# W laid out transposed with its low-rank product added by VectorE, and tile 0's scores as products of 78 columns of their own

**Profiler page.** One profiled execution on the slowest core, in us unless ns is written; L12 is line 12 of the kernel. 1 busy time (PEld: TensorE's weight loads), 2 busy tenths in 40 slices (PEclk: granted clock), 3 DMA queues, 4 the chain that ended last, 5 costly groups with the idle time before them and its releaser, 6 DMA issues.

```text
span 301.1 us, 6508 instructions
## 1 busy us (share of the span) xinstructions
PE 294.9 (98%) x2072; PEld 282.1 (94%) x2072; DVE 230.4 (77%) x799; ACT 182.8 (61%) x538; POOL 223.9 (74%) x274
## 2 busy tenths in 40 slices
PE   7999999999999999999999999999999999999994
PEld 4899999999999999999999999999999999999994
DVE  3787778885887778788497787778777887788785
ACT  2775666563775666566465666567666755675652
POOL 4477877785687877777578877787788778877864
PEclk9999999999999999999999999999999999999999
DMA  7863765452785494465266578544445555444113
GB/s 202 336 196 138 244 211 210 144 189 90 257 273 208 155 262 172 168 210 211 86 184 200 210 244 295 199 147 157 168 177 211 210 208 183 149 163 165 47 70 139
DMA packets 16895, 56.39 MB, mean 187 GB/s; under 512 B 2135, under 2 KB 2407, under 8 KB 16862
## 3 DMA queue, kind: packets, MB, share of 16 engines
q1 hardware_dynamic: 16425, 55.19, 53.1%
q10 hardware_dynamic: 436, 0.80, 0.8%
HBM read 35.84 MB, written 16.78 MB: 175 GB/s over the span
## 4 chain that ended last, share of the span: by engine, by line
PE 95%; DMA 2%; DVE 1%; ACT 0%; ACTq 0%; POOLq 0%; issue 0%; DVEq 0%; POOL 0%
PE y_ps L633 68%; PE a_ps L692 10%; PE y_ps L701 10%; PE y_ps L672 2%; PE c_ps L623 2%; DMA low_out_sb<-in_low_out 2%; PE a_ps L640 1%; PE y_ps L644 1%; PE c_ps L633 1%; PE y_ps L779 0%; PE y_ps L783 0%; PE y_ps L775 0%; PE c_ps L614 0%; ACT squares L522 0%; DVE x L878 0%; DVE up_st L996 0%
## 5 line engine op out<-in xcount | busy, mean ns | idle before, releaser
L633 PE MATMUL y_ps<-wc,xT 128*128 128x256 f32 x1512 | 223.3, 301 | 0.0
L633 PEld LDWEIGHTS y_ps<-wc,xT 128*128 128x128 f32 x1512 | 209.4, 189 | 1.9
L406 POOL TENSOR_TENSOR x_bias<-x,bias_g 128x512 f32<-128x512 f32 x63 | 81.4, 1292 | 56.2 <-DVE x L878 56.2
L392 POOL TENSOR_TENSOR xT<-xt_raw,xT 128x512 fp32r<-128x512 f32 x64 | 83.0, 1298 | 0.1
L508 ACT ACTIVATE expd<-y_ps,neg_max,rs 128x77 f32<-128x77 f32 x63 | 26.2, 416 | 79.0 <-DVE neg_max L861 79.0
L419 POOL TENSOR_TENSOR rs<-stat_eps,half_neg 128x2 f32<-128x2 f32 (+1 forms) x66 | 45.6, 690 | 5.2
L922 DVE SCALAR_TENSOR_TENSOR o_sb<-y_ps,rs,x_bias 128x512 f32<-128x512 f32 x63 | 46.8, 743 | 0.2
L522 ACT ACTIVATE squares<-x,x_nmean 128x512 f32<-128x512 f32 x63 | 44.7, 710 | 1.9 <-DVE x_nmean L886 1.9
L701 PEld LDWEIGHTS y_ps<-stacks,pT 110*128 110x128 f32 x254 | 39.3, 190 | 5.5
L850 DVE BATCH_NORM_STATS2 bn<-x_sb 128x6 f32<-128x512 f32 x64 | 43.8, 684 | 0.0
L878 DVE SCALAR_TENSOR_TENSOR x<-a_ps,x_sb 128x512 f32<-128x512 f32 x63 | 42.6, 677 | 0.5 <-PE a_ps L692 0.4
(11 more groups left out here) (102 smaller groups left out, 193.2 us busy)
## 6 DMA issues: line engine op xcount, KB each, us to landing
x_sb<-in_x SPq DMA_DIRECT2D x32, 512.0 KB, 4.4
xt_raw<-in_xt SPq DMA_DIRECT2D x31, 512.0 KB, 5.3
out<-o_sb SPq DMA_DIRECT2D x31, 512.0 KB, 3.0
stacks<-v_hi SPq DMA_DIRECT2D x2, 308.0 KB
w_all<-in_w SPq DMA_DIRECT2D x2, 256.0 KB, 6.5
stacks<-v_hi SPq DMA_DIRECT2D x2, 252.0 KB
stacks<-v_lo SPq DMA_DIRECT2D x2, 252.0 KB
stacks<-v_hi SPq DMA_DIRECT2D x2, 192.0 KB
```

What stands on the lines that cost most here:

```text
L392: pool.tensor_tensor(xT[:, k % TRING, 1, :, :], xt_raw[:, k % XRING // UNIT, k % UNIT, :, :], xT[:, k % TRING, 0, :, :].bitcast(F32), ALU. ...
L406: pool.tensor_tensor(x1_bias[:, q, :], x1[:, j, :], bias_g[:, :], ALU.add).then_inc(x1b_ready, 1)
L633: mm = pe.matmul(y_half(k, h)[:, 0:n], xT[:, k % TRING, part, c, :], wc[:, c, w, h * H:h * H + n], start=(c == 0 and part == 0 and w == 0) ...
```

**Old kernel.**

| | before |
|---|---|
| time, median of 3 | 303.2 us (303.02 to 303.3) |
| the profiled execution | 302.94 us, span 301.1 us |
| TensorE (PE) busy | 294.9 us, 98% of the span |
| VectorE (DVE), GpSimd (POOL), ScalarE (ACT) busy | 230.4, 223.9, 182.8 us |
| granted TensorE clock | 1.00 |
| share of the chain that ended last | PE 95%, DMA 2%, DVE 1% |

**Reference program.**

```python
def xattn(h, ctx):                       # per batch
    p = softmax(einsum('bsd,bvd->bsv', h, ctx))
    return einsum('bsv,bvd->bsd', p, ctx)

def ffn(h):
    low = up_aux @ (lora_up @ (lora_down @ down_aux))
    return einsum('bsi,oi->bso', h, W) + b + einsum('bsi,oi->bso', h, low)

x = x + tanh(g_xattn) * xattn(layernorm(x), ctx)
x = x + tanh(g_ffn) * ffn(layernorm(x))
```

**Patch.** W comes from the host as chunks of its transpose, so TensorE transposes nothing; `low_rank` stands alone in PSUM, already multiplied by the gate, and VectorE adds the gated W to it in SBUF. ScalarE takes the high part of each sum, VectorE the low parts of chunks 0, 1 and 3, GpSimd that of chunk 2. Tile 0's scores are twelve products of 78 columns into a bank of their own, eight of them ahead of W's columns; tile 0's right half is then twelve products of 256 columns. The small factors are padded to 112 and 64 rows, the first context load takes 80 rows, and the loads of tile 0's transposed x and of W's chunk 3 change places in their queues. ScalarE makes the gate ahead of `up_st`.

```diff
     BY = 16
+    V_UP = -(-V // BY) * BY
     assert TB == 2 * HB and VP + R <= 96 and D == 512 and B == 4 and TAIL % BY == 0 and V <= PACK[2] <= PACK[1] <= P
...
         def scores(k):
+            if k == 0:
+                return c_ps[:, 0:V]
             return y_half(k, 1)[:, H:H + V]
 
...
+
+        def w_block(c):
+
+            return w_all[:, 2 + c * D:2 + (c + 1) * D]
...
             sp.dma_start(low_in_sb[:, :], low_in).then_inc(ld_in, 16)
             load_w(sp, 0)
+            sp.dma_start(xt_raw[:, 0, 0, :, :].rearrange("p c r -> p (c r)"), xt_in[0, :, 0:D]).then_inc(ld_first_xt, 16)
             load_w(sp, 2)
-            load_w(sp, 3)
...
                 if not real(t):
                     if real(t + 2):
                         x_lo(t + 2, k + 2)
+                    if t == -2:
+                        pool.wait_ge(w_hi_ok, 3)
+                        pool.tensor_tensor(wc[:, 2, 1, 0:D], w_block(2), wc[:, 2, 0, 0:D].bitcast(F32), ALU.subtract)\
+                            .then_inc(third_lo_ok, 1)
...
             pool.tensor_copy(xT[:, 0, 0, :, :], xt_raw[:, 0, 0, :, :]).then_inc(x0_hi, 1)
+            pool.wait_ge(ct_lo_ok, 1)
+            pool.tensor_copy(wc[:, :, 1, D:D + V], ct_part(0, 1)[:, :, 1:VP].bitcast(F32)).then_inc(c_cols_lo, 1)
             for k in (-2, -1):
                 step(k, k)
...
-            act.dma_start(c_rows[1:VP, :], ctx_in[0]).then_inc(ld_ctx, 16)
+            act.dma_start(c_rows[1:1 + V_UP, :], ctx_in.rearrange("b v d -> (b v) d")[0:V_UP, :]).then_inc(ld_ctx, 16)
             act.dma_start(low_out_sb[:, :], low_out).then_inc(ld_out, 16)
             load_w(act, 1)
-            act.dma_start(xt_raw[:, 0, 0, :, :].rearrange("p c r -> p (c r)"), xt_in[0, :, 0:D]).then_inc(ld_first_xt, 16)
+            load_w(act, 3)
...
-            act.wait_ge(low_mm, 2)
-            act.activation(up_st[:, :], up_bank(), ACT.Copy).then_inc(up_hi_ok, 1)
-            prep(0, TURN)
-            act.wait_ge(ct_hi_ok, 1)
-            act.activation(wc[:, :, 0, D:D + V], ct_part(0, 0)[:, :, 1:VP].bitcast(F32), ACT.Copy).then_inc(c_cols, 1)
             act.wait_ge(ld_w[0], 16)
             act.activation(tg[:, :], w_all[:, 0:2], ACT.Tanh).then_inc(tg_ok, 1)
             act.wait_ge(tg_ok, 1)
             act.activation(tg_row[:, :], tg[:, 0:1], ACT.Copy).then_inc(row_gate, 1)
+            act.wait_ge(low_mm, 2)
+            act.activation(up_st[:, :], up_bank(), ACT.Copy, scale=tg[0:LR, 1:2]).then_inc(up_hi_ok, 1)
+            prep(0, TURN)
+            act.wait_ge(ct_hi_ok, 1)
+            act.activation(wc[:, :, 0, D:D + V], ct_part(0, 0)[:, :, 1:VP].bitcast(F32), ACT.Copy).then_inc(c_cols, 1)
 
             for c in range(KC):
-                act.wait_ge(w_tr, c + 1)
-                act.activation(wc[:, c, 0, 0:D], w_bank(c), ACT.Copy, scale=tg[:, 1:2]).then_inc(w_hi_ok, 1)
+                act.wait_ge(w_sum_ok, c + 1)
+                act.activation(wc[:, c, 0, 0:D], w_block(c), ACT.Copy).then_inc(w_hi_ok, 1)
...
             def score_part(c, part, w):
-                return pe.matmul(y_half(0, 1)[:, 0:H + VP], xT[:, 0, part, c, :], wc[:, c, w, H:H + H + VP],
+                return pe.matmul(c_ps[:, 0:VP], xT[:, 0, part, c, :], wc[:, c, w, D:D + VP],
                                  start=(c == 0 and part == 0 and w == 0), stop=(c == KC - 1 and part == 1), skip_group_check=True)
 
+            def right_part(c, part, w):
+                return pe.matmul(y_half(0, 1)[:, 0:H], xT[:, 0, part, c, :], wc[:, c, w, H:2 * H],
+                                 start=(c == 0 and part == 0 and w == 0), stop=(c == KC - 1 and w == 1), skip_group_check=True)
+
             def first_scores():
 
                 pe.wait_ge(x0_hi, 1)
-                pe.wait_ge(c_cols, 2)
+                pe.wait_ge(c_cols, 1)
                 pe.wait_ge(ct_lo_ok, 1)
                 for c in range(KC):
+                    score_part(c, 0, 0)
+                pe.wait_ge(c_cols_lo, 1)
+                for c in range(KC):
+                    score_part(c, 0, 1)
+                for c in range(KC):
                     pe.wait_ge(w_hi_ok, c + 1)
-                    score_part(c, 0, 0)
+                    right_part(c, 0, 0)
                     cw_part(c, 0, 0)
                     cw_part(c, 1, 0)
+                    if c == 0:
+                        pe.wait_ge(xl_ready, 1)
+                        for i in range(KC):
+                            mm = score_part(i, 1, 0)
+                        mm.then_inc(s_ready, 1)
                 for c in range(KC):
-                    pe.wait_ge(w_lo_ok, c + 1)
-                    score_part(c, 0, 1)
-                pe.wait_ge(xl_ready, 1)
+                    right_part(c, 1, 0)
                 for c in range(KC):
-                    mm = score_part(c, 1, 0)
-                mm.then_inc(s_ready, 1)
+                    if c == 2:
+                        pe.wait_ge(third_lo_ok, 1)
+                    else:
+                        pe.wait_ge(w_lo_ok, min(c, 2) + 1)
+                    right_part(c, 0, 1)
                 for c in range(KC):
                     mm = cw_part(c, 0, 1)
                 mm.then_inc(cw_mm, 1)
...
-            def w_transposes(c):
-                pe.wait_ge(ld_w[c], 16)
-                for o in range(KC):
-                    pe.matmul(w_bank(c)[:, o * P:(o + 1) * P], w_part[:, c, o, :], ident[:, :],
-                              is_transpose=True, start=(o == 0), stop=False, skip_group_check=True)
-
             def low_rank(c):
-                pe.matmul(w_bank(c), dn_st[:, c * P:(c + 1) * P], up_st[:, :], start=False, stop=True,
-                          skip_group_check=True).then_inc(w_tr, 1)
+                pe.matmul(w_bank(c), dn_st[:, c * P:(c + 1) * P], up_st[:, :], start=True, stop=True).then_inc(low_rank_mm, 1)
 
             pe.wait_ge(ld_out, 16)
             pe.matmul(up_bank(), low_out_sb[:, 0:LR], low_out_sb[:, LR:LR + D], start=True, stop=True)\
                 .then_inc(low_mm, 1)
             prep(0, TURN)
-            w_transposes(0)
-            w_transposes(2)
             pe.wait_ge(dn_ok, 1)
             pe.wait_ge(up_ok, 1)
-            low_rank(0)
-            w_transposes(1)
-            low_rank(1)
-            low_rank(2)
-            w_transposes(3)
-            low_rank(3)
+            for c in range(KC):
+                low_rank(c)
             all_tiles(step, prep, T - 3)
             last_three()
...
             dve.wait_ge(up_hi_ok, 1)
-            dve.tensor_tensor(up_st[LQ:2 * LQ, :], up_bank()[LQ:2 * LQ, :], up_st[LQ:2 * LQ, :].bitcast(F32),
-                              ALU.subtract).then_inc(up_ok, 1)
+            dve.scalar_tensor_tensor(out=up_st[LQ:2 * LQ, :], in0=up_bank()[LQ:2 * LQ, :], scalar=tg[LQ:2 * LQ, 1:2],
+                                     in1=up_st[LQ:2 * LQ, :].bitcast(F32), op0=ALU.mult, op1=ALU.subtract).then_inc(up_ok, 1)
             prep(0, TURN)
-            dve.tensor_tensor(wc[:, :, 1, D:D + V], ct_ps(0)[:, :, 1:VP], ct_part(0, 0)[:, :, 1:VP].bitcast(F32), ALU.subtract)\
-                .then_inc(c_cols, 1)
+            for c in range(KC):
+                dve.wait_ge(ld_w[c], 16)
+                dve.wait_ge(low_rank_mm, c + 1)
+                dve.scalar_tensor_tensor(out=w_block(c), in0=w_block(c), scalar=tg[:, 1:2], in1=w_bank(c),
+                                         op0=ALU.mult, op1=ALU.add).then_inc(w_sum_ok, 1)
             dve.wait_ge(row_gate, 1)
             dve.memset(tg_row[0:1, :], 1.0).then_inc(row_gate_ok, 1)
-
-            for c in range(KC):
+            row_stats(0, 0)
+            for c in (0, 1, 3):
                 dve.wait_ge(w_hi_ok, c + 1)
-                dve.scalar_tensor_tensor(out=wc[:, c, 1, 0:D], in0=w_bank(c), scalar=tg[:, 1:2],
-                                         in1=wc[:, c, 0, 0:D].bitcast(F32), op0=ALU.mult, op1=ALU.subtract)\
+                dve.tensor_tensor(wc[:, c, 1, 0:D], w_block(c), wc[:, c, 0, 0:D].bitcast(F32), ALU.subtract)\
                     .then_inc(w_lo_ok, 1)
-                if c == 2:
-                    row_stats(0, 0)
             ctx_rows_lo(0)
             all_tiles(step, prep, T - 2)
...
+    def padded(a):
+
+        rows = -(-a.shape[0] // 16) * 16
+        return np.concatenate([a, np.zeros((rows - a.shape[0], a.shape[1]), a.dtype)])
...
-    rows = np.reshape(L0_ffn_W, (d // 128, 128, d // 128, 128))
-    rows = np.reshape(np.transpose(rows, (1, 2, 0, 3)), (128, d * d // 128))
+    rows = np.reshape(np.transpose(L0_ffn_W), (d // 128, 128, d))
+    rows = np.reshape(np.transpose(rows, (1, 0, 2)), (128, d * d // 128))
...
-        "low_in": np.concatenate([thrice(np.transpose(L0_ffn_lora_down)), L0_ffn_down_aux], axis=1),
-        "low_out": np.concatenate([thrice(L0_ffn_lora_up), np.transpose(L0_ffn_up_aux)], axis=1),
+        "low_in": padded(np.concatenate([thrice(np.transpose(L0_ffn_lora_down)), L0_ffn_down_aux], axis=1)),
```

(8 more changed lines are left out.)

**Predicted.** Only the start would change: low_out's transfer, then TensorE, bound it. TensorE alone gains 0.6 us, VectorE takes most back: together -0.2 us, perhaps a few tenths lost at tile 0, so 303.0 us, range 302.2 to 304.0.

**Effect.** Run time went up by 1.4%.

The changed kernel takes 307.51 us (median of 6, 306.81 to 308.18) against 303.25 us for the kernel before in the same runs: a ratio of 1.0139, 95% interval 1.0124 to 1.0154, or 4.3 us slower. The forecast was 303.0 us with a range up to 304.0. No execution took the median itself: three lie at 306.81 to 306.89 us and three at 308.14 to 308.18, and the profile is of one of the first three.

A forecast was written before the change was run, and what follows sets the result against it.

The forecast's parts named there:

- TensorE will idle about 1 us: At the start, ahead of the last products before tile 0's left half: TensorE waits about 1 us for VectorE.
- The transposes' removal: On TensorE at the start: sixteen transposes of W go, eight of them on the chain, a gain of 0.9 us.
- The products of 78 columns: Tile 0's scores on TensorE: twelve products at 0.07 us each; with the twelve of 256 columns, +0.3 us.
- VectorE's row: VectorE at the start: four sums, tile 0's statistics and three low parts, about 5.5 us from near 9.5 us.
- The context rows' low part: VectorE ahead of tile 0's maximum: 0.74 us, later than before; a few tenths may be lost.
- The padded loads: Transfers at the start: they may land sooner, giving at most about 0.45 us.

**Why the prediction was wrong.**

The prediction said 303.0 us, no change; the kernel took 307.51 us against 303.25. The main cause, the largest of three parts, is TensorE's clock. With W's transposes gone TensorE stood idle for 1.22 us ahead of the low-rank products, and the granted clock fell to 0.50 (1.2 GHz) from about 10.3 to 17.2 us. In that stretch a pair of context products took 0.85 us, at full clock 0.46, and eight products of 78 columns 1.56 us instead of 0.82. Tile 0's left half began at 19.59 us, where it began at 15.96 before; in a kernel with the gap filled and VectorE's sums cut short, where TensorE does the same products at full clock without a wait, it began at 16.57 us, though its low-rank products began 0.15 us later (9.86 against 9.71). With only the gap filled, by five products that compute nothing, the clock stayed up and the time was 305.62 us: 1.9 us back from the median, 1.2 from the changed kernel's three quicker executions. In the kernel before, a like gap of 1.03 us, made by moving eight transposes, gave 305.4 to 305.7 us in three executions at a mean clock of 0.993, and 304.21 us in one at 0.997, against 303.2 us without it.

The Trainium skill, "TensorE: Matmul & The Clock Gate", Part 1, names two states of the clock, 1.2 and 2.4 GHz, and has how busy the engine has been of late choose between them; the trace agrees, at 1.00 and 0.50 on either side of a fall behind 1.22 us of idle time.

The clock is not all of it: with the clock kept up the time was still 1.6 us above the forecast's upper bound, so other terms were too small as well. Step by step:

- "TensorE will idle about 1 us", booked as a wait and no more. This is the step that failed first: idle time was priced at its own length, and the clock was taken as given, a term put at nothing that cost 1.9 us. Besides, the idle time that counted was another one. The prediction put it ahead of the last products; it stood ahead of the low-rank products, in time that used to be filled for nothing.
- The transposes' removal, a gain of 0.9 us for the eight that stood on the chain. Not seen: the other eight, which cost nothing, had filled the wait.
- The products of 78 columns, estimated at 0.07 us each, +0.3 us in all. They take 0.10 us at full clock, and that part of the change alone made the kernel before 0.78 us slower (304.00 against 303.22). With the transposes' gain, TensorE's work from the first of the low-rank products to tile 0's left half takes 6.71 us at full clock and with VectorE's sums cut, against 6.77 before: a gain of 0.06 us where 0.6 was forecast.
- VectorE's row, estimated at 5.5 us from about 9.5 us. It took 5.65 us but began at 10.29: the context's low part ended 0.53 us later than before, and the first sum then waited 0.21 us for its low-rank product. The length was right and the row's importance too, once the clock is up: with the gap filled the chain runs over VectorE, and with the four sums cut to a column as well the time went from 305.62 to 304.33 us. In the changed kernel as it is the row is hidden. There, taking 1 us out of it by ending a collision with GpSimd left 306.95 to 307.12 us in three executions of four, where the changed kernel's at a like clock took 306.81 to 306.89.
- The context rows' low part at 0.74 us, with a few tenths lost behind it. It took 1.76 us, because a GpSimd operation had begun just ahead of it and ran beside it; kept apart it took 0.74 us again. With the clock up TensorE stood still for 0.76 us behind this part of VectorE's row, in two waits. Keeping the two apart then gave 305.24 us against 305.62, not clear of the noise.
- The padded loads, up to 0.45 us sooner. low_out landed at 6.57 us before, and at 6.87 to 7.43 us in the four profiles of the changed loads whose chain shows it. Whether the padding or the new order of the loads does this was not tried. In the changed kernel's own profile low_out's product begins at 7.07 us instead of 6.62, right behind low_in's, which took 1.91 us instead of 1.07.

So the 4.3 us over the kernel before in the same runs become 2.4 with the gap filled and 1.0 with VectorE's sums cut as well. In that order 1.9 are the clock's, 1.4 those of VectorE's row (with the sums cut, the collision with GpSimd was gone too), and 1.0 is left (304.33 against 303.33), in which low_out's later landing is about half a microsecond; the rest was not taken apart. In another order the parts would differ, as the low clock hides VectorE's row.

**What to carry to other kernels.**

An instruction that runs in time which its engine must wait anyway looks free to remove. On TensorE it may be what keeps the clock up: look at what is left in that stretch, and price the work behind a new gap at half clock as one of the cases. And when a slow engine hides another's longer row, mending the first shows the second, so an estimate of what a mend brings needs both rows.

**What the runs showed of the hardware.**

- The same program gets different clocks. With a gap of 1.03 us in the kernel before, the clock stayed up in the execution that was profiled, and three others had a lower mean. The changed kernel had a mean clock of 0.986 to 0.989 in its three executions of 306.8 to 306.9 us, and of 0.982 or 0.983 in its three of 308.1 to 308.2 us. One profile with a mean of 0.987 has a stretch of 6.8 us at 0.50; one of a variant with the same gap and a mean of 0.983 has 10.2 us.
- The granted clock in the records reads 1.00 from the first microsecond, but the first sixteen passes of the identity took 3.78 us, and ten like them, later in the filled kernel, 1.16 us: about 0.24 and 0.12 us each. The start runs at about half pace without the column showing it, and not always for as long: the next two products, those of low_in, took 1.07 us in the profile of the kernel before and 1.92 us in that of the same kernel with eight transposes moved behind them.
- VectorE's operation on two tensors in SBUF took 1.76 us instead of 0.74 when GpSimd had begun one 0.15 us ahead of it. Where VectorE's began first, in the kernel before and with the sums cut, it kept its 0.74 us, and GpSimd's took 1.59 and 1.44 us instead of 1.29. The Trainium skill, "GPSIMD Engine Reference", Specifications, has the two engines share their way into SBUF, with contention for a VectorE instruction with two SBUF inputs; the traces agree, at 1.76 against 0.74 us.
